# Two empty steps in place of one behind each pair of projection groups, in an attention and expert layer on eight cores

## What was changed

The number of empty steps behind each two groups becomes a function of the pair in whose steps they lie: one in pair 0, two in pairs 1 to 6. The extra empty step that pairs 5 and 6 had behind the third and fourth norm group of K goes into that rule. The empty steps behind the last two groups don't count against the end of the plan, as the single one did not before. In pairs 1 to 4 the list holds V for two pairs of heads at a time (W, 172 runs in 16 groups of two), in pairs 5 and 6 V for one (140 runs in 14).

```diff
+def rests(g):
+
+    return 1 if g == 0 else 2
+
 def fill_plan(g):
...
                 runs += [(two, part, phase, u) for u in range(n_steps(kind))]
 
-        runs.append(None)
-        if two == (("NK", 2), ("NK", 3)) and g >= 5:
-            runs.append(None)
+        runs += [None] * rests(g)
...
-        return plan, at >= len(runs) - 1
+        return plan, at >= len(runs) - rests(g)
```

## The computation

```
xn  = layernorm(x)                                  # x: 4 x 4096 x 1024
Q, K, V = xn@Wq+bq, xn@Wk+bk, xn@Wv+bv              # 16 heads of 64
att = layernorm(relu(softmax(Q K^T / 8) V @ Wo + bo))
e   = argmax(xn @ Wr^T)                             # one of 8 experts
ffn = layernorm(gelu(xn @ W1[e] + b1[e]) @ Wo2 + bo2 + xn) * gamma + beta
out = x + att + ffn
```

## Baseline

| what | value |
|---|---|
| time, median of 3 runs | 1822.62 us (1821.84 to 2044.84) |
| profiled execution, its own time | 1836.06 us |
| its span on the slowest core | 1834.4 us |
| TensorE matmul busy | 1661.1 us (91%) |
| ScalarE busy | 1316.2 us (72%) |
| VectorE busy | 837.3 us (46%) |
| exponentials (L1279), 1024 | 1052.1 us busy, idle before them 60.5 us, 47.7 us of it ended by the scores (L1035) |

### Its profile

One profiled execution on the slowest core, in us unless ns is written; L12 is line 12 of the kernel. 1 busy time (PEld: TensorE's weight loads), 2 busy tenths in 40 slices (PEclk: granted clock), 3 DMA queues, 4 the chain that ended last, 5 costly groups with the idle time before them and its releaser, 6 DMA issues.

```text
span 1834.4 us, 40388 instructions; the slowest of 8 cores (1798.3 to 1834.4 us)
## 1 busy us (share of the span) xinstructions
PE 1661.1 (91%) x14176; PEld 942.6 (51%) x14176; DVE 837.3 (46%) x1651; ACT 1316.2 (72%) x1510; POOL 331.0 (18%) x419
## 2 busy tenths in 40 slices
PE   3779999999999999999989998887789999999996
PEld 3555564455454454454454453333466666666662
DVE  5752353454453443443353353316505535455645
ACT  3658899999999999999999999994643332332220
POOL 3220000000010000000000000012144443443320
PEclk9999999999999999999999999998899999999998
DMA  8734344345574453354344446753776564665541
GB/s 226 211 72 81 59 82 81 71 82 82 81 105 76 70 82 70 70 82 77 63 82 70 70 70 150 161 106 122 244 229 216 191 201 170 223 206 182 189 149 45
DMA packets 48612, 224.72 MB, mean 123 GB/s; under 512 B 7648, under 2 KB 8288, under 8 KB 46112
## 3 DMA queue, kind: packets, MB, share of 16 engines
q0 software_dynamic: 37904, 186.02, 44.9%
q1 hardware_dynamic: 9936, 35.72, 6.0%
q10 hardware_dynamic: 576, 0.32, 0.1%
HBM read 284.95 MB, written 96.99 MB: 208 GB/s over the span
## 4 chain that ended last, share of the span: by engine, by line
PE 83%; issue 6%; DVE 4%; ACT 3%; another core or an unknown queue 1%; DMA 1%; SPq 0%; DVEq 0%; ACTq 0%; POOL 0%; POOLq 0%
PE accAB L1046 23%; PE sc L1035 14%; PE zp L813 13%; PE yp L826 12%; PE fb L920 8%; PE fb L932 5%; PE yp L1136 3%; ACT P L1279 2%; PE fb L942 1%; DMA xt<-xseq 1%; PE fb L872 1%; PE fb L925 1%; PE tp L993 1%; PE yp L853 1%
## 5 line engine op out<-in xcount | busy, mean ns | idle before, releaser
L1279 ACT ACTIVATE P<-sc,tiny 128x1024 bf16<-128x1024 f32 x1024 | 1052.1, 1131 | 60.5 <-PE sc L1035 47.7
L1035 PE MATMUL sc<-QT,KT 64*128 64x512 bf16 x2048 | 404.8, 379 | 50.8 <-ACT P L1279 34.9
L813 PE MATMUL zp<-xeT,w1r 128*128 128x256 bf16 (+6 forms) x2048 | 280.1, 282 | 19.5 <-ACT hT L1185 19.4
L1185 ACT ACTIVATE hT<-zp,b1s 128x256 bf16<-128x256 f32 (+6 forms) x256 | 117.8, 464 | 245.9 <-PE zp L813 203.3
L1035 PEld LDWEIGHTS sc<-QT,KT 64*128 64x128 bf16 x2048 | 124.7, 93 | 298.5 <-issue 270.0
L826 PE MATMUL yp<-wo,hT 128*128 128x512 bf16 x1024 | 258.4, 380 | 0.0
L813 PEld LDWEIGHTS zp<-xeT,w1r 128*128 128x128 bf16 x2048 | 201.4, 99 | 107.7 <-issue 24.8
L1046 PE MATMUL accAB<-P,V_b 64*128 64x512 bf16 x1536 | 235.2, 378 | 10.1 <-remote 8.5
L1046 PE MATMUL accAB<-P,V_a 64*128 64x512 bf16 x1536 | 235.0, 376 | 4.5 <-issue 1.1
L920 PE MATMUL fb<-xnT,wqk 64*128 64x512 bf16 x1344 | 221.5, 377 | 4.8 <-DVE KT L1430 3.5
L714 POOL DMA_DIRECT2D w1bf<-w_c x128 | 62.7, 490 | 838.1 <-ACT P L1279 838.0
(11 more groups left out here) (192 smaller groups left out, 1440.6 us busy)
## 6 DMA issues: line engine op xcount, KB each, us to landing
w1bf<-w_c POOLq DMA_DIRECT2D x128, 512.0 KB, 5.9
xt<-xseq SPq DMA_DIRECT2D x32, 512.0 KB, 7.2
wo2bf<-wo_c POOLq DMA_DIRECT2D x16, 512.0 KB, 6.2
wo<-wo2bf SPq DMA_DIRECT2D x16, 512.0 KB, 5.2
res_scr<-rt SPq DMA_DIRECT2D x16, 512.0 KB, 4.8
xn_scr<-xnf POOLq DMA_DIRECT2D x16, 256.0 KB, 7.5
wqk<-wq_c POOLq DMA_DIRECT2D x8, 256.0 KB, 5.5
wqk<-wk_c POOLq DMA_DIRECT2D x8, 256.0 KB, 7.1
```

Source lines behind the costliest of these rows:

```text
L813: ins = te.matmul(zp[z % 2][:, 0:CAPS[e]], w1r[k % 8][:, kc * 256 + (ic % 2) * 128:kc * 256 + (ic % 2 + 1) * 128], xeT[:, lo:lo + CAPS[e]] ...
L1035: ins = te.matmul(sc[n % 2][:, h * 512:(h + 1) * 512], KT[g % 2][h * 64:(h + 1) * 64, c * 128:(c + 1) * 128], QT[g % 2][h * 64:(h + 1) * 6 ...
L1185: se.activation(out=hT[:, ic * HR + lo:ic * HR + lo + n], in_=zp[z % 2][:, 0:n], func=AF.Gelu, bias=bias).then_inc(f_G, 1)
L1279: se.activation(out=P[n % 6][:, :], in_=sc[n % 2][:, :], func=AF.Exp, bias=negm[g % 2][:, :], scale=0.125).then_inc(s_P, 1)
```

## Forecast, written ahead of the run

ScalarE was taken to set the pace in pairs 1 to 6, busy 135.36 of 140 us. A gain of 15 us less 7 us given back made 8 us, forecasting 1815 us, range 1802 to 1838.

## On the chip

The edit saved 0.62% of the run time.

| | before | after |
|---|---|---|
| median of 20 runs each | 1825.83 us | 1812.37 us |
| ratio, 95% interval | 1 | 0.9938 [0.9911, 0.9966] |
| profiled execution, span of its slowest core | 1834.4 us | 1805.8 us |
| pairs 1 to 4 together | 543.9 us | 541.6 us |
| pairs 5 and 6 together | 275.0 us | 265.0 us |

The change gains 0.6%, some 11 us. The ratio, here and in the experiments, compares fast runs alone, while the medians take in the slow ones too, in which one die shows a lower granted clock and takes over 1% longer, so that the ratio isn't the quotient of the medians. A pair's time is taken from the start of its first exponential to that of the next pair's first, as the median of the eight cores of the profiled execution; the spans differ more than the medians because core 3 of the kernel before also stood idle for 9.0 us near the end of pair 7.

The account below looks back on a forecast made before the run.

Parts of the forecast that it names:

- the place: The 92 places behind two groups in pairs 1 to 6, at most 0.29 us to win at each, 27 us in all.
- The limit: In pairs 1 to 6, better spacing can win only ScalarE's idle time on the scores, 31.4 us in 800 us.
- The mechanism: Behind two groups, one empty step of about 1.01 us is shorter than VectorE's 1.41 us of copies; two, 2.02 us, cover them.
- its own example: Behind two groups, TensorE resumes only at 708.80 with three runs; the next exponential but one comes 0.29 us late.
- the drains' part: Some of ScalarE's 40 waits in the row belong to the drains and the norms; no separate size was given.
- the 15 counted: Half of ScalarE's 31.4 us of idle time on the scores in pairs 1 to 6, counted as removed: 15 us.
- The price: In pairs 1 to 4, runs packed into fewer steps cost 11 us, perhaps a third hidden by the score buffer: 7 us back.
- the density that costs: Runs a step at which TensorE's step outlasts the 1.01 us exponential; pairs 5 and 6, with fewer runs, stay below.
- The sum: Over the whole kernel, 15 us gained less 7 us given back: a net gain of 8 us.

## Review

### Why the prediction came out right in its time, and missed the place

The cause of the gain, shown: the kernel before had, in pairs 5 and 6, two groups of projections ending at step 65 and two at step 97, just as VectorE began to drain the accumulators, that is, to copy them out, as it does once for every 32 steps. The groups' copies (1.40 us) stood behind the drain (1.22 us), with one empty step to cover both, and TensorE stood 1.28 us at the next projection with the values and scores queued behind it; the exponentials came 2.0 to 4.0 us late, 12.8 us in four places (late is counted from the distance between their starts, over the 0.997 us of undisturbed ones). The change moved all these ends away from there, and 2.6 us are left. Moving the ends by one step, with single empty steps kept, gave a ratio of 0.995 [0.9932, 0.9968]; two empty steps in pairs 1 to 4 alone gave 0.9987 [0.9969, 1.0006]. Putting the ends back at the drains in the kernel after, with one empty step there, gave 1.0003 [0.9972, 1.0035], and 8.2 of the 10.0 us won in pairs 5 and 6 were gone; one more empty step there brought the gain back (0.995 [0.993, 0.9969]).

Point by point:

- The limit: the prediction said that only ScalarE's idle time on the scores, 31.4 us in 800, could be won. Pairs 1 to 6 won 12.3 us (543.9 and 275.0 us became 541.6 and 265.0), so it was not passed; but it was no true limit, since the exponentials of these pairs came 52.6 us late in all, part of which shows as busy time.
- The mechanism held in kind: VectorE's copies outlast one empty step, and a longer rest covers them. It was weaker at an ordinary place than the prediction read. In its own example, a full step of projections behind one empty step on core 3, TensorE's row shows no idle time before them (they begin at 708.80, the copies end at 708.66); on that core TensorE waited for the copies in 16 of the 64 places of pairs 1 to 4, 7.3 us in all.
- The step that failed is the place. The prediction spread the gain over all 92 ends of two groups at up to 0.29 us each, took half of the idle time for it, 15 us, and set the drains aside as a part that would stay. It is the drains' part that went, 13.6 us, of it 10.2 us in four places. The first four steps behind the empty ones, where the ordinary places' gain should lie, won 6.4 us in all of the 15 counted. Probably the rest stays because the first step behind the empty ones has three runs of projections in most places of either kernel. The longest waits of the profile before, up to 2.7 us where an ordinary place has 0.29, said that a few places counted; the prediction read the sum and the count and passed over the longest.
- The price was about right: 7 us for the denser stretches of pairs 1 to 4, measured 7.9 us (lateness in the steps further behind the empty ones, 5.3 to 13.2 us). It does not show as idle time. These pairs' idle time fell by 9 us while their busy time rose by 8, since exponentials that come just late enough to lose their overlap count as busy.
- Pairs 5 and 6 stayed below the density that costs, nearly as predicted: 1.0 us of lateness in those steps before, 1.4 after.
- The sum: 15 less 7 made 8 us forecast. Measured, the drains' 13.6, which the sum had at nothing, and 6.4 for the 15, less 8.3 for the price, make 11.7 us; the ratio says 11.3 us of 1825.83. That 8 came near 11 is in part luck: the missing drains and the oversized 15 offset each other.

VectorE took the groups' copies behind the drain: they began at 1034.10, 1.15 us after the drain's start, though their groups had ended at 1033.00. TensorE held back the values behind a projection that waited: they needed only the drain, over at 1034.17, and began at 1036.26. Both agree with the Trainium skill, PSUM — Partial Sum Buffer, section "Engine vs sequencer instructions", which calls VectorE's queue strictly first in, first out and has matmuls start in program order.

What stays open: whether another order of VectorE's work at the drain, copies first, would do as well, and what the gain and the price in pairs 1 to 4 are each alone. Neither was tried.

### What to carry to other kernels

Where engines pass work in order, look for the few long waits before the many short ones: two periodic schedules (here ends of groups mostly 10 to 13 steps apart, drains every 32) collide at certain steps, and a change of spacing can win by moving the collisions, whatever it was thought to do. Before a rest is lengthened everywhere, try to shift the schedule by one step; here that alone gave most of the gain (0.995 against 0.9938), without the denser stretches. And count lateness by the distance between starts: an engine whose instructions overlap hides up to a tenth of a microsecond each in its busy time.

### What the runs showed of the hardware

The same stall had two prices. On core 1 of the kernel before, step 69 of pair 5 has the same wait of TensorE as in pair 6, but a smaller loss:

```profile
900.07 0.61 PE L920 MATMUL fb<-xnT,wqk 64*128 64x512 bf16 x4 [1.28 <-DVE KT L1430]
...
902.18 1.11 ACT L1279 ACTIVATE P<-sc,tiny 128x1024 bf16<-128x1024 f32 x1 [2.03 <-PE sc L1035]
```

The windows view of that core, behind the wait in pair 5 and behind the one in pair 6 (the granted clock is the number behind POOL's):

```profile
901.50:904.00 2.50, 2.50 (x26) 1.36 (x24) 2.27 (x3) 1.82 (x2) 0.14 (x1) 1.00 0.00 0
...
1035.70:1039.20 3.50, 3.35 (x18) 1.12 (x20) 3.18 (x5) 0.16 (x2) 0.00 (x0) 0.52 0.00 0
```

In pair 6 the granted clock fell to 0.52, the lower of its two levels (1.2 and 2.4 GHz), for nearly all of this stretch, after 1.7 us in which TensorE's matmuls were busy 0.42 us; in pair 5 it stayed at 1.00 after a wait of the same 1.28 us. ScalarE was idle 3.34 us in the one and 2.03 us in the other, 1.3 us more with the lower clock. Over the eight cores, the four drain places of pairs 5 and 6 are 32: in 20 of them the clock was at its lower level for a part of the late stretch, and the exponentials came 3.2 to 4.0 us late in all, in the other 12 2.0 to 2.3 us. After the change no core shows the lower level anywhere in pairs 1 to 6; with the ends put back at the drains and one empty step there, 6 of the 32 places do. By an estimate from the 12, four stalls at the full clock come to some 8.6 us of the 12.8, so that about 4 us of what the change won there is the clock's. What decides at which place it falls stays open.

The Trainium skill, TensorE: Matmul & The Clock Gate, section "Part 1: The HAM clock gate (the "warmup" mystery)", says of the rise of the clock that its time varies from run to run; these places, where one plan met the same stall with and without a fall, show the like of its fall.
